# A transformer block's MLP on one core: its last buffers 864 bytes higher, and TensorE's program for the second layer written out

## The chip, the core and the metric

One NeuronCore of a Trainium2 chip runs the whole block in one launch. The metric is the device time of an execution in microseconds (us). TensorE (PE) multiplies, VectorE (DVE), ScalarE (ACT) and GpSimd (POOL) do the elementwise work, and SyncE (SP) issues all DMAs. Each engine has its own program and waits on semaphores that the others raise.

## The reference

For 32 batches of 128 tokens with 576 features, all in float32:

```python
h = modulate(rmsnorm(x, g1, D), scale_msa, shift_msa)
...
x = x + gate_msa[:, None, :] * o
h2 = modulate(rmsnorm(x, g2, D), scale_mlp, shift_mlp)
m = jax.nn.gelu(h2 @ fc1_w.T + fc1_b, approximate=True) @ fc2_w.T + fc2_b
x = x + gate_mlp[:, None, :] * m
return x
```

Attention has 16 heads of 36 features; the hidden layer of the MLP has 2304 features. The shifts, scales and gates come from a small projection of the condition.

## The kernel before

Attention runs first, batch after batch, in `attention_stage`. The MLP (`mlp_stage`) follows on the same engines. Every float32 matrix is split into a high part (`hi`, type fp32r) and the rest (`lo`), and a product is the sum of three matmuls, hi by hi, hi by lo and lo by hi.

**fc1.** The batches go in nine blocks: two blocks of two batches and seven of four (`BLOCKS`). A block has nine steps n (`MP` = 9), a step two tiles t, and `fc1_tile` (L1567) gives a tile 14 matmuls: the weights `w1` are the stationary operand (128 columns, loaded ahead of each matmul), the normed rows the moving one, with 256 columns in blocks of two batches and 512 in blocks of four. Block 0 reads its rows from `h2_hi` and `h2_lo`, which attention wrote; the others read `hb_hi` and `hb_lo`, two buffers in turn (`h_of`). ACT applies GELU (L1589), DVE forms sums of it (L1599 to L1602), and SP stores them to DRAM (`gelu_sums`). Between steps, PE transposes the rows of a coming batch (L1718, 128 columns). fc1's program is written out on all engines.

**fc2.** The batches go in 16 pairs. A pair's product is made with seven products of half-size blocks instead of eight, so the operands are sums: a pair has nine steps k, each with seven products (`PRODUCTS`) of three matmuls with 288 columns at L1780, 21 in a step and 189 in a pair, 3024 in all. Here the stationary operand is `a_hi` or `a_lo` and the moving one the weights `w2`. SP loads `a_lo_raw` six steps ahead (`load_a`), DVE completes it (L1910), ACT makes `a_hi` (L1832, three buffers in turn by k), DVE makes `a_lo` (L1916, six slots in turn: (9 x odd + k) mod 6). Step k uses `w2[k]`. The last three steps of pair 15 are ordered differently (`last_tiles`, L1739).

At the turn of a pair the seven PSUM banks are read out: ACT copies the first product to `p1` (`p1_of`, L1838), DVE forms u2 and u4 from it (`post_a`), then takes the next pair's `a_lo`, and then does the other five (`post_b`; all seven at L1923). In step k = 0 of the next pair each product waits for its bank: the first for `p1_made`, the others for `post` at 7p - 7 + (1, 2, 4, 5, 6, 7) (`bank_free`). The tenth matmul of a pair is the first of the fourth product and waits for the fourth `post`, which is a `u` (u3).

`run_pairs` (L1498) orders the pairs on PE, ACT, DVE and SP alike: pair 0 and pair 15 are written out, and a loop in the engine's own program, with a counter in a register, makes the 14 between in seven turns of an odd and an even pair. In the loop the numbers waited for are worked out in registers.

```python
    def run_pairs(eng, pair):
        pair(0, 0, 0, True, False)
        with eng.Fori(0, PAIRS // 2 - 1) as two:
            pair(2 * two + 1, two, 1, False, False)
            pair(2 * two + 2, two + 1, 0, False, False)
        pair(PAIRS - 1, PAIRS // 2 - 1, 1, False, True)
```

**Places.** The MLP's buffers lie at fixed addresses in each partition of SBUF, counted from `base` by the class `Places`: seven pairs of w1 (9216 bytes each), two w2 buffers (16,128 each), two g buffers (7168 each), three rows of 2560, a tail of 3584, a small area, and then the last ones from `w2_back` on. h2 and the first two w1 pairs lie just below `base` (h2_hi at base - 28,672, h2_lo at base - 23,552). From `w2_back` hang these buffers: w2[2] at `w2_back`; `hb` 1 at `h(1)` = `w2_back` + 16,128 and `hb` 0 at `h(0)` = 20,480 above that; and in their place, once fc1 is done, w2[3] and a_hi[1] (in `h(1)`), a_lo slot 4, a_hi[2], a_lo slot 5 and the results c, p1, u2, u3, u4 (in `h(0)`). a_hi[0] and a_lo slot 3 lie in h2; w2[4] to w2[8] lie where w1 was; a_lo slots 0 to 2 lie in the rows and the tail.

Of the kernel before, what the change touches and what calls it, by code (L numbers as in the profile page):

```python
# [53 lines left out]
PAIRS = B // 2  # L54
# [48 lines left out]
class Places:  # L103
# [29 lines left out]
        return self.tail() + self.C  # L133

    def w2_back(self):
        return self.small() + 160

    def h(self, i):
        return self.w2_back() + self.W2 + (1 - i) * self.H
# [1219 lines left out]
def mlp_stage(nc, ctx, fc1_w, fc1_tail, fc1_bt, fc2_w, gate2_d, gb2_d, x1_d, x1g_d, g_d, out, coef, ident, minus_half,  # L1359
# [107 lines left out]
    def x_plan(blk):  # L1467
        if blk == LAST:
            return []
        first, count = BLOCKS[blk + 1]  # L1470
        steps = ((3, 4, 5), (5, 6, 7)) if blk == 0 else tuple((2 * i, 2 * i + 1, 2 * i + 2) for i in range(count))
        return [(first + i,) + steps[i] for i in range(count)]
# [25 lines left out]
# [5 lines that stand above are left out]
            pair(2 * two + 2, two + 1, 0, False, False)  # L1503
        pair(PAIRS - 1, PAIRS // 2 - 1, 1, False, True)

    def wait_used(eng, p, k):

        if k < 0:
            p, k = p - 1, k + MP
        if k == MP - 1:  # L1510
            eng.wait_ge(prod_done, 7 * p + 7)
        else:
            eng.wait_ge(z_step, (MP - 1) * p + k + 1)

    def a_slot(odd, k):
        return (MP * odd + k) % 6
# [20 lines left out]
    def fc1_tile(pe, blk, n, t):  # L1537

        q = blk * MP + n
        hi, lo, count = h_of(blk)  # L1540
        w_hi, w_lo, w_x, _, _ = w1[n]
        dst = banks_of(blk, n)[t]
        if blk == 0 and t == 0:
            if n < EARLY:
                pe.wait_ge(done.early_split, n + 1)
                pe.wait_ge(done.qk_scaled, 4 * B - 1 + n)
                pe.wait_ge(done.v_left, 4 * B - 1 + n)
                pe.wait_ge(done.h_hi_made, B + 2)
            else:
                pe.wait_ge(w1_hi_made, n - EARLY + 1)  # L1550
            if n == 2:
                pe.wait_ge(done.exp_done, 4 * HG * B)
            if n == 3:
                pe.wait_ge(gelu_done, 4)
        if q >= 4 and t == 0:
            pe.wait_ge(gelu_done, 2 * (q - 1))
        passes = [(w_hi[:, t, k, :], hi[:, k, 0:count, :]) for k in range(KF)]
        passes += [(w_lo[:, t, k, :], hi[:, k, 0:count, :]) for k in range(KF)]
        passes += [(w_x[:, t, :], hi[:, KF, 0:count, :])]
        passes += [(w_hi[:, t, k, :], lo[:, k, 0:count, :]) for k in range(KF)]  # L1560
        passes += [(w_x[:, t, :], lo[:, KF, 0:count, :])]
        for i, (w, a) in enumerate(passes):
            if blk == 0 and n >= EARLY and t == 0 and i == KF:
                pe.wait_ge(w1_split, n - EARLY + 1)
            if (blk, n, t, i) == (0, 0, 0, 2 * KF + 1):
                pe.wait_ge(done.h_split, B + 2)
            ins = nc.tensor.matmul(dst, w, a, start=(i == 0), stop=(i == len(passes) - 1))  # L1567
        ins.then_inc(f_done, 1)
# [41 lines left out]
    def sync(sp):  # L1610
# [74 lines left out]
        def pair(p, half, odd, first, last):  # L1685
            for k in range(MP):
                if not (last and k + 6 >= MP):
                    wait_used(sp, p, k)
                    load_a(p + (k + 6) // MP, odd ^ ((k + 6) // MP), (k + 6) % MP)
                if not first:  # L1690
                    if k in (3, 5):
                        store_out(p - 1, (k - 3) // 2)
                if first and k == 5:
                    sp.wait_ge(g_out[0], 16 * ((STEPS + 1) // 2))
                    sp.wait_ge(g_out[1], 16 * (STEPS // 2))
                if k in (6, 8):
                    load_rows(p, (k - 6) // 2)
# [12 lines left out]
    def tensor(pe):  # L1710
        def x_transposed(b):
            pe.wait_ge(x_scaled, b - 1)
            if b == 2:
                pe.wait_ge(done.o_normed, 4 * B)
            if b >= 3:
                pe.wait_ge(h_made, KT * (b - 2))
            for k in range(KT):
                last = nc.tensor.transpose(x_flat[:, k * P:(k + 1) * P], xin[b % 2][:, k * P:(k + 1) * P], ident[:, :])  # L1718
            last.then_inc(x_t, 1)

        for blk, (first, count) in enumerate(BLOCKS):
            xs = x_plan(blk)
            if blk > 0:
                pe.wait_ge(h_split, first + count - 2)
            for n in range(4 if blk == 0 else 0, MP):
                for t in range(2):
                    fc1_tile(pe, blk, n, t)
                for b, _, t, _ in xs:
                    if n == t:
                        x_transposed(b)  # L1730


        bank_free = (None, 1, 2, 4, 5, 6, 7)

        def product_step(k, odd, i, s, bank):
            _, w_lo, w_hi = w2[k]
            hi, lo = a_hi[k % 3], a_lo[a_slot(odd, k)]
            for j, (a, w) in enumerate(((hi, w_hi), (hi, w_lo), (lo, w_hi))):
                ins = nc.tensor.matmul(acc[:, bank, 0:NH], a[:, s, :], w[:, s, :],  # L1739
                                       start=False, stop=(k == MP - 1 and j == 2))  # L1740
            if k == MP - 1:
                ins.then_inc(prod_done, 1)

        def last_tiles(p, odd):


            pe.wait_ge(a_split, MP * p + MP - 1)
            for i, (s, bank) in enumerate(PRODUCTS[0:3]):
                for k in (MP - 3, MP - 2):
                    product_step(k, odd, i, s, bank)  # L1750
            pe.wait_ge(a_split, MP * p + MP)
            for i, (s, bank) in enumerate(PRODUCTS[0:3]):
                product_step(MP - 1, odd, i, s, bank)
            for i, (s, bank) in enumerate(PRODUCTS[3:]):
                for k in range(MP - 3, MP):
                    product_step(k, odd, i, s, bank)

        def pair(p, half, odd, first, last):
            for k in range(MP):
                if last and k >= MP - 3:  # L1760
                    continue
                if first:
                    pe.wait_ge(w2_split, k + 1)
                pe.wait_ge(a_split, MP * p + k + 1)
                _, w_lo, w_hi = w2[k]
                hi, lo = a_hi[k % 3], a_lo[a_slot(odd, k)]
                for i, (s, bank) in enumerate(PRODUCTS):
                    if k == 0 and not first:
                        if i == 0:
                            pe.wait_ge(p1_made, p)  # L1770
                        else:
                            pe.wait_ge(post, 7 * p - 7 + bank_free[i])
                    if k == 0 and first:
                        if i == 0:
                            pe.wait_ge(x_squared, MADE)
                            pe.wait_ge(h_made, KT * MADE)
                        elif bank < 4:
                            pe.wait_ge(gelu_done, ALL - 2 if bank < 2 else ALL)
                    for j, (a, w) in enumerate(((hi, w_hi), (hi, w_lo), (lo, w_hi))):
                        ins = nc.tensor.matmul(acc[:, bank, 0:NH], a[:, s, :], w[:, s, :],  # L1780
                                               start=(k == 0 and j == 0), stop=(k == MP - 1 and j == 2))
                    if k == MP - 1:
                        ins.then_inc(prod_done, 1)
                if k < MP - 1:
                    ins.then_inc(z_step, 1)
            if last:
                last_tiles(p, odd)

        run_pairs(pe, pair)

    def scalar(act):
        def square_x(b):
# [32 lines left out]
        def a_hi_of(p, half, odd, k, first):  # L1825
            s = a_slot(odd, k)
            act.wait_ge(a_summed, MP * p + k + 1)
            if not (first and k < 3):
                wait_used(act, p, k - 3)
            if first and k == 2:  # L1830
                act.wait_ge(f_done, ALL)
            nc.scalar.activation(a_hi[k % 3][:, :, :], a_f[s][:, :, :], ACT.Copy).then_inc(a_hi_made, 1)  # L1832
# [187 lines left out]
    def gpsimd(pool):  # L2020
        for blk in range(LAST):
            xs = x_plan(blk)
            for n in range(MP):
# [6 lines left out]
                if b is not None:  # L2030
                    pool.wait_ge(row_in[b % 2], 32 * (b // 2 + 1))
                    nc.gpsimd.tensor_tensor(row[b % 2][:, :], row[b % 2][:, :], bias[b % 2][:, :], ALU.add
                                            ).then_inc(biased, 1)

    return MlpPrograms(load_w1, load_x, load_fc1_b, store_g, fc1_tile, w1_hi_of, gelu, w1_lo_of, g_sums, sync, tensor, scalar,
                       vector, gpsimd)

# [36 lines left out]
```

## Time and profile before

| what | before |
|---|---|
| median of 3 runs | 1734.61 us (1730.53 to 1741.16) |
| the profiled execution | 1734.3 us |
| its span, first to last instruction | 1732.5 us |
| granted TensorE clock, mean | 0.994 |
| PE busy | 1697.6 us (98% of the span) |
| DVE, ACT, POOL busy | 1139.4, 957.7, 504.8 us |
| instruction DMA packets | 39 (0.64 MB) |

The profile holds one execution. Attention takes the first half; fc1 runs to about 1318 us and fc2 from there to the end. PE's busy time counts each matmul from its start to a modelled end, and matmuls overlap, so what a matmul costs the path is the distance from its start to the next start.

### The profile page before, as it was taken

To read this page: it belongs to the slowest core of one execution; us is meant where nothing else is said; L and a number is where in the kernel's file an instruction comes from. 1 tells how busy PE (TensorE), PEld (TensorE's weight loads), DVE (VectorE), ACT (ScalarE), POOL (GpSimd) and SP (SyncE) were. 2 spreads that over 40 slices of the span, in tenths; PEclk is the share of its full clock that TensorE was granted. 3 is DMA by queue.
4 is the path that set the end of the run, shared out by engine and by line. 5 is a ranking of instruction groups with operands and counts; after the bars stand their busy time and mean duration, and the time that the engine had idled before them with its cause. 6 is when DMAs were issued, how large, how long until landed. Compare 5 with 4: busy or idle time off the path is not lost.

```text
span 1732.5 us, 35575 instructions
## 1 busy us (share of the span) xinstructions
PE 1697.6 (98%) x11672; PEld 1540.6 (89%) x11672; DVE 1139.4 (66%) x2724; ACT 957.7 (55%) x2165; POOL 504.8 (29%) x740
## 2 busy tenths in 40 slices
PE   6999999999999999999999999999999999999998
PEld 3799999999999999998998888888888999999998
DVE  4788888888888888887633433432336666766676
ACT  4777777777777777776754434443434333333332
POOL 1355555565555555554011111111000000000000
PEclk8999999999999999999999999999999999999999
DMA  9501111111011111023546676666356676666665
GB/s 257 159 29 55 37 45 54 54 54 54 33 49 54 54 54 48 34 70 110 183 167 225 219 241 229 231 224 230 132 186 205 206 221 202 208 218 205 200 217 178
DMA packets 111443, 244.04 MB, mean 141 GB/s; under 512 B 12160, under 2 KB 27276, under 8 KB 111376
## 3 DMA queue, kind: packets, MB, share of 16 engines
q1 hardware_dynamic: 111376, 243.17, 43.7%
q8 instruction: 39, 0.64, 0.1%
q14 instruction: 28, 0.23, 0.0%
HBM read 157.97 MB, written 85.16 MB: 140 GB/s over the span
## 4 chain that ended last, share of the span: by engine, by line
PE 94%; DVE 2%; DMA 1%; ACT 1%; SPq 1%; issue 1%; DVEq 0%; ACTq 0%
PE acc L1567 27%; PE acc L1780 22%; PE q_ps L661 20%; PE y_ps L722 7%; PE pt_ps L691 3%; PE ts_ps L681 3%; PE ts_ps L673 2%; PE tk_ps L673 2%; PE o_ps L697 1%; PE y_ps L599 1%; PE y_ps L641 1%; PE y_ps L709 1%; PE acc L1718 1%; PE o_ps L699 1%; DMA ada<-ada_b_dram 1%
## 5 line engine op out<-in xcount | busy, mean ns | idle before, releaser
L1303 POOL TENSOR_TENSOR rpow<-ssg,minus_half 128x8 f32<-128x8 f32 x128 | 221.9, 1734 | 320.6 <-DVE ssg L1200 320.6
L1780 PE MATMUL acc<-w_hi,a_hi 128*128 128x288 f32 x987 | 292.9, 297 | 4.0 <-DVE a_lo L1916 3.8
L1780 PE MATMUL acc<-w_hi,a_lo 128*128 128x288 f32 x987 | 291.4, 295 | 0.0
L1780 PE MATMUL acc<-w_lo,a_hi 128*128 128x288 f32 x987 | 291.1, 295 | 0.0
L1832 ACT ACTIVATE a_hi<-a_lo_raw 128x896 fp32r<-128x896 f32 x144 | 137.0, 952 | 218.1 <-PE acc L1780 217.3
L1589 ACT ACTIVATE g<-acc,fc_b 128x512 f32<-128x512 f32 (+1 forms) x162 | 101.9, 639 | 247.4 <-PE acc L1567 241.6
L897 ACT ACTIVATE pr<-ts_ps,neg_max 128x128 f32<-128x128 f32 x512 | 145.5, 367 | 97.5 <-DVE neg_max L1151 97.4
L1780 PEld LDWEIGHTS acc<-w_hi,a_hi 128*128 128x128 f32 x987 | 185.9, 188 | 7.6 <-issue 4.4
L1599 DVE TENSOR_TENSOR g<-g 128x256 f32<-128x256 f32 (+1 forms) x81 | 31.9, 394 | 237.9 <-ACT g L1589 237.9
L1780 PEld LDWEIGHTS acc<-w_lo,a_hi 128*128 128x128 f32 x987 | 185.7, 188 | 0.0
L1780 PEld LDWEIGHTS acc<-w_hi,a_lo 128*128 128x128 f32 x987 | 185.7, 188 | 0.0
L1916 DVE TENSOR_TENSOR a_lo<-a_lo_raw,a_hi 128x896 fp32r<-128x896 f32 x144 | 156.5, 1087 | 16.8 <-ACT a_hi L1832 15.9
L1567 PE MATMUL acc<-hb_hi,w_hi 128*128 128x512 f32 (+1 forms) x576 | 152.0, 386 | 0.3 <-DVE hb_lo L1890 0.3
L1567 PE MATMUL acc<-hb_hi,w_lo 128*128 128x512 f32 (+1 forms) x576 | 150.0, 382 | 0.0
L1567 PE MATMUL acc<-hb_lo,w_hi 128*128 128x512 f32 (+1 forms) x576 | 149.8, 382 | 0.0
L661 PE MATMUL q_ps<-wq_lo,h_hi 128*128 128x432 f32 x512 | 149.5, 374 | 0.0
L1140 DVE SCALAR_TENSOR_TENSOR pt_lo<-pt_ps,pt_hi 128x512 f16<-128x512 f32 x128 | 87.6, 684 | 81.5 <-ACT pt_hi L905 81.5
L661 PE MATMUL q_ps<-wq_hi,h_hi 128*128 128x432 f32 x512 | 132.3, 380 | 7.5 <-DVE wq_x L1028 6.6
L1567 PEld LDWEIGHTS acc<-hb_lo,w_hi 128*128 128x128 f32 x576 | 104.9, 189 | 22.8
L1567 PEld LDWEIGHTS acc<-hb_hi,w_lo 128*128 128x128 f32 x576 | 104.8, 188 | 22.8
L947 ACT ACTIVATE qs<-ts_ps 108x512 fp32r<-108x512 f32 x128 | 76.6, 598 | 84.3 <-PE ts_ps L673 84.3
L1567 PEld LDWEIGHTS acc<-hb_hi,w_hi 128*128 128x128 f32 x576 | 102.6, 188 | 21.7 <-DVE hb_lo L1890 0.5
(202 smaller groups left out, 3868.7 us busy)
## 6 DMA issues: line engine op xcount, KB each, us to landing
a_lo_raw<-gelu_sums SPq DMA_DIRECT2D x144, 384.0 KB, 3.3
gelu_sums<-g SPq DMA_DIRECT2D x63, 768.0 KB, 4.0
xin<-x_dram SPq DMA_DIRECT2D x32, 288.0 KB, 2.9
xres<-x_dram SPq DMA_DIRECT2D x32, 288.0 KB, 3.2
gate<-gate_msa_rows SPq DMA_DIRECT2D x32, 288.0 KB, 4.0
x_after_attention<-x SPq DMA_DIRECT2D x32, 288.0 KB, 2.1
row<-x_after_attention SPq DMA_DIRECT2D x32, 288.0 KB, 4.4
bias<-gated_fc_bias_rows SPq DMA_DIRECT2D x32, 288.0 KB, 4.7
```

The lines of the kernel that those rows point to most:

```text
L661: ins = nc.tensor.matmul(q_ps[:, g % 2, 0:GC], a[:, k * P:(k + 1) * P], mov, start=(n == 0), stop=(n == 13))
L673: ins = nc.tensor.transpose(dst[0:ST, i * T:(i + 1) * T].bitcast(F32R), stack[:, c:c + ST], ident_r[:, :])
L722: ins = nc.tensor.matmul(y_ps[:, c, 0:NH], a[:, k * P:(k + 1) * P], mov, start=(n == 0), stop=(n == 13))
L897: nc.scalar.activation(pr[:, i * T:(i + 1) * T], ts_ps[:, i * T:(i + 1) * T], ACT.Exp, bias=neg_max[:, i:i + 1]).then_inc(exp_done, 1)
L947: nc.scalar.activation(qs[0:ST, :], ts_ps[0:ST, :], ACT.Copy).then_inc(stack_read, 1)
L1140: nc.vector.scalar_tensor_tensor(out=pt_lo[:, :], in0=pt_ps[:, :], scalar=P_SCALE, in1=pt_hi[:, :], op0=ALU.mult, op1=ALU.subtract).then_i ...
L1303: nc.gpsimd.tensor_tensor(rpow[:, :], ssg[:, :], minus_half[:, :], ALU.pow).then_inc(qk_pow, 1)
L1567: ins = nc.tensor.matmul(dst, w, a, start=(i == 0), stop=(i == len(passes) - 1))
L1589: nc.scalar.activation(g[q % 2][:, 0:pairs, 2 * t:2 * t + 2, :].rearrange("p a s t -> p a (s t)"), banks_of(blk, n)[t].rearrange("p (a s) ...
L1780: ins = nc.tensor.matmul(acc[:, bank, 0:NH], a[:, s, :], w[:, s, :], start=(k == 0 and j == 0), stop=(k == MP - 1 and j == 2))
L1832: nc.scalar.activation(a_hi[k % 3][:, :, :], a_f[s][:, :, :], ACT.Copy).then_inc(a_hi_made, 1)
L1916: nc.vector.tensor_tensor(a_lo[s][:, :, :], a_f[s][:, :, :], a_hi[k % 3][:, :, :].bitcast(F32), ALU.subtract).then_inc(a_split, 1)
```

## The change

`w2_back` returns an address 864 bytes higher (1024 instead of 160 above the small area), and with it move all buffers that hang from it. And PE's fc2 program no longer comes from `run_pairs` but from `every_pair`, which writes out all 16 pairs with Python numbers in place of registers; ACT, DVE and SP keep `run_pairs`.

```diff
     def w2_back(self):
-        return self.small() + 160
+        return self.small() + 1024
...
+    def every_pair(eng, pair):
+
+        for p in range(PAIRS):
+            pair(p, p // 2, p % 2, p == 0, p == PAIRS - 1)
+
...
-        run_pairs(pe, pair)
+        every_pair(pe, pair)
```

## Rows read from the trace of the kernel before

**Rows 1.** The chain that ended last: shares of the span by engine, by line.

```profile
PE 94%; DVE 2%; DMA 1%; ACT 1%; SPq 1%; issue 1%; DVEq 0%; ACTq 0%
PE acc L1567 27%; PE acc L1780 22%; PE q_ps L661 20%; PE y_ps L722 7%; PE pt_ps L691 3%; PE ts_ps L681 3%; PE ts_ps L673 2%; PE tk_ps L673 2%; PE o_ps L697 1%; PE y_ps L599 1%; PE y_ps L641 1%; PE y_ps L709 1%; PE acc L1718 1%; PE o_ps L699 1%; DMA ada<-ada_b_dram 1%
```

**Rows 2.** Windows: stretch, us, busy by engine (instructions), clock, DMA share, GB/s.

```profile
892.00:1318.50 426.50, 426.50 (x1886) 344.46 (x1887) 149.35 (x323) 174.12 (x326) 59.25 (x56) 1.00 0.63 212
1333.90:1724.50 390.60, 390.43 (x2915) 387.38 (x2916) 264.19 (x444) 135.79 (x154) 0.00 (x0) 1.00 0.67 207
```

**Rows 3.** Chain in order of time, fc2: start us, us, what.

```profile
1374.75 25.34 PE acc L1780 x189
1400.09 50.62 PE acc L1780 x378
1450.72 50.59 PE acc L1780 x378
1501.32 50.63 PE acc L1780 x378
```

**Rows 4.** Timeline of weight loads (PEld): start, us, what, idle before.

```profile
1476.00 0.19 PEld L1780 LDWEIGHTS acc<-w_hi,a_hi 128*128 128x128 f32 x1 [0.16 <-DVE u L1923]
...
1501.32 0.19 PEld L1780 LDWEIGHTS acc<-w_hi,a_hi 128*128 128x128 f32 x1 [0.24 <-DVE u L1923]
...
1703.77 0.19 PEld L1780 LDWEIGHTS acc<-w_hi,a_hi 128*128 128x128 f32 x1 [0.15 <-DVE u L1923]
```

**Rows 5.** Timelines of ACT and DVE at the start of pair 7.

```profile
1497.85 0.41 ACT L1838 ACTIVATE p<-acc 128x288 f32<-128x288 f32 x1 [2.31 <-PE acc L1780]
...
1499.45 1.08 DVE L1916 TENSOR_TENSOR a_lo<-a_lo_raw,a_hi 128x896 fp32r<-128x896 f32 x1
1500.45 0.45 DVE L1923 TENSOR_TENSOR c<-u,acc 128x288 f32<-128x288 f32 x1
1500.82 0.45 DVE L1923 TENSOR_TENSOR u<-u,acc 128x288 f32<-128x288 f32 x1
```

**Rows 6.** DMA queues and issues, 1330 to 1400 us, then 1400 to 1700 us.

```profile
q1 hardware_dynamic: 5472, 13.57, 63.7%
q8 instruction: 4, 0.07, 0.3%
...
q1 hardware_dynamic: 25525, 62.81, 67.9%
issues: line engine op xcount, KB each, median us to landing
a_lo_raw<-gelu_sums SPq DMA_DIRECT2D x106, 384.0 KB, 3.3
```

**Rows 7.** Chain in order of time, fc1 blocks 0, 1 and 2, and transposes.

```profile
845.87 6.71 PE acc L1567 x56
...
867.07 6.57 PE acc L1567 x56
873.64 0.55 PE acc L1718 x5
...
919.59 13.12 PE acc L1567 x56
```

**Rows 8.** Timeline of PE: starts of k = 1, 6 and 7, pairs 7 and 8.

```profile
1503.00 0.30 PE L1780 MATMUL acc<-w_hi,a_hi 128*128 128x288 f32 x1
...
1516.94 0.29 PE L1780 MATMUL acc<-w_hi,a_hi 128*128 128x288 f32 x1
...
1519.74 0.30 PE L1780 MATMUL acc<-w_hi,a_hi 128*128 128x288 f32 x1
...
1528.29 0.30 PE L1780 MATMUL acc<-w_hi,a_hi 128*128 128x288 f32 x1
...
1542.26 0.29 PE L1780 MATMUL acc<-w_hi,a_hi 128*128 128x288 f32 x1
...
1545.02 0.29 PE L1780 MATMUL acc<-w_hi,a_hi 128*128 128x288 f32 x1
```

**Rows 9.** Instructions that read or write a_hi: ns minimum, median, maximum.

```profile
L1832 ACT ACTIVATE a_hi<-a_lo_raw x144: 931/953/957, 1312.6 to 1719.7; 128x896 fp32r<-128x896 f32 x144
L1916 DVE TENSOR_TENSOR a_lo<-a_lo_raw,a_hi x144: 1079/1085/1094, 1316.2 to 1720.7; 128x896 fp32r<-128x896 f32 x144
```

## The prediction

> **What bounds the kernel now.** I read the page first: the chain of work that ended last is TensorE (PE) for 94% of the span, and its two largest lines are fc1's matmul at L1567 (27%) and fc2's at L1780 (22%) [rows 1]. The reader is to see that whatever the change does must show in the spacing of matmuls or in a gap between them. Next the windows by stage: in the 426.5 us of fc1's seven blocks of four batches PE is busy for all 426.50 us, and in 390.6 us of fc2 for 390.43 us, with the clock granted at 1.00, which is the 2.4 GHz level [rows 2]. So there is no idle time to win; only spacing is left, and the busy time of one matmul (297 ns) hides it, since matmuls overlap. The spacing is in the chain in order of time: each turn of fc2's loop is one piece of 378 matmuls in 50.59 to 50.63 us, 133.9 ns each [rows 3].
>
> **Part one, TensorE's fc2 program written out.** It removes from PE's queue seven turns of a loop (branch, counter, sums for the values waited for) and adds nothing to any other engine; ScalarE (ACT), VectorE (DVE) and SyncE keep their loops. No wait is added or dropped, no DMA is issued by PE, and the order of the 3024 matmuls stays. What can it win? If the branch cost time, a gap would stand between turns. The pieces of rows 3 follow one another to 0.02 us. They are cut only because in each odd pair the weight load of the tenth matmul sits idle for 0.24 us until DVE's step `u` of the pair before [rows 4]. That step starts at 1500.82 and takes 0.45 us, so it ends at 1501.27 and the load starts at 1501.32; before it stand ACT's copy `p` and DVE's own queue [rows 5]. So the one gap in a turn is set by ACT and DVE, whose programs do not change. Pair 15 shows what PE written out *together with* ACT and DVE is like, as all three have it outside their loops: its gap is 0.15 us, that of an even pair in the loop 0.16 us [rows 4]. The most that writing out could win is therefore 7 x (0.24 - 0.15) = 0.6 us, and if all these gaps went, 7 x 0.24 + 8 x 0.16 = 3.0 us. I take 0, because the releaser is DVE in both kinds of pair; bounds -3.0 and 0.
>
> What it adds is code. In 1330 to 1400 us, with two pairs outside the loop and the loop's first turn, the instruction queue moved 4 packets in 70 us, one every 17.5 us; in 1400 to 1700 us the DMA view lists no instruction queue at all [rows 6]. Written out, the pairs 3 to 14 (12 x 25.3 = 304 us) need some 304 / 17.5 = 17 packets more. One packet is about 0.3% x 16 engines x 70 us / 4 = 0.84 us, for which one of 16 engines is busy, so the data loads lose nothing that counts: they land in 3.3 us [rows 6] and are issued six steps of 2.8 us ahead. PE itself loses nothing if a packet is asked for ahead. The first turn, fetched as it ran, says so: its second half takes 25.34 us for 189 matmuls, and a later turn 50.6 / 2 = 25.3 [rows 3]. So does fc1, which is written out. I take 0; the dear end is a rival below.
>
> The Trainium skill (Runtime: NRT & Kernel Launch, "Instruction fetch mechanics") says that a taken branch whose target lies outside the fetched window stalls for a fetch, and that kernels prefer unrolling for this. By that rule each turn would pay a fetch and the change would win it; rows 3 and 6 show neither a gap nor a fetch in the loop, so the trace does not agree for a body of this size.
>
> **Part two, buffers up by 864 bytes.** 864 is 13.5 x 64. Counted from `base`, the offset of `w2_back` goes from 122,528 (1914 x 64 + 32) to 123,392 (1928 x 64). Every other buffer that fc1's and fc2's matmuls read lies at a multiple of 64 from `base` already. So before the change the moved ones (both `hb` buffers, w2 2 and 3, a_lo 4 and 5, a_hi 1 and 2) are 32 bytes out of step with the rest, and afterwards all are in step. What does step do to PE? Two places show both kinds.
>
> *fc1.* Block 0 reads h2 (in step with w1), block 1 reads hb (out of step) with the same weights and 256 columns: 56 matmuls take 6.71 us in block 0 and 6.57 us in block 1, 119.8 against 117.3 ns [rows 7]. So being in step costs 2.5 ns there. Block 1 has 252 matmuls (9 x 2 x 14): +0.6 us. The 7 x 252 = 1764 matmuls of 512 columns run at 13.12 us for 56, 234.3 ns [rows 7]; none is in step today. Bounds: +2.1%, the same share, is 4.9 ns or +8.7 us; the same 2.5 ns is +4.4 us; below nothing, the best in-step ratio of fc2 (next paragraph, -1.1% of 413 us) is -4.6 us. I take 0 for them. The reason: a weight load goes with each matmul, and the transposes of 128 columns come at 0.55 us for five, 110 ns each, however short they are [rows 7]; a matmul of 256 columns is close to that floor, and a load that is a little slower shows. At 512 columns the load has 234 ns.
>
> The Trainium skill (TensorE: Matmul & The Clock Gate, "Step-by-step: what each phase is for") says that the weight load has a read port of its own and takes no read bandwidth from the running matmul. By that rule step is worth nothing anywhere and this part is 0; rows 7 differ from it by 2.5 ns at 256 columns.
>
> *fc2.* Steps k = 0 and 6 of a pair use only buffers in step, the other seven are mixed: 7 x 21 x 16 = 2352 matmuls are touched. Mixed steps k = 1 to 5 take 1542.26 - 1528.29 = 13.97 us in pair 8 and 1516.94 - 1503.00 = 13.94 us in pair 7, for 105 matmuls: 133.0 and 132.8 ns. The in-step k = 6 takes 2.76 and 2.80 us for 21: 131.4 and 133.3 ns [rows 8]. So step is worth -1.5 to +0.4 ns a matmul, -3.5 to +0.9 us in all; halfway, -0.5 ns, gives -1.2 us, and I take that.
>
> The other engines touch the moved buffers too. ACT's 144 splits write three a_hi buffers of both residues in 931 to 957 ns, and DVE's 144 take 1079 to 1094 ns [rows 9]; both wait for PE, so they count as 0. Attention (the first 866 us) reads none of it.
>
> **Sum.** 0 (program) + 0.6 (block 1) + 0 (512 columns) - 1.2 (fc2) = -0.6 us. The profiled execution took 1734.3 us, of which 1732.5 is the span and 1.8 lies around it; it stands 0.3 under the median of 1734.6. Both give 1733.7 to 1734.0; I say 1734.0.
>
> **Rivals.**
> *In step is dear in fc1 too.* The 512-column matmuls lose 2.5 to 4.9 ns: 1734 + 4.4 to 8.7 = 1738 to 1743 us. For it: block 0 is the only fc1 in step and is slower. Against: fc2's in-step matmuls of 288 columns aren't. 17%.
> *Everything at its best.* -3.0 (all gaps) - 4.6 - 3.5 = -11 us: 1723. For it: the pair-8 rate; against it, pair 7 in the same step, and gaps set by DVE. 8%.
> *The fetch stalls PE (the slower side).* Place: fc2 from pair 3 on. If PE asks for its next packet only at the end of the last one, 17 packets cost 0.84 us each, +14 us (1748), or, at the 3.3 us in which a data load lands, +56 us (1790). It is over 1% from 1.02 us a packet. For it: DMA is at 0.67 there and the code is new; against it, the first turn, which was fetched the same way beside the same loads, at full rate. 6%.
> *The loop's turns do pay.* By a fetch at each of seven back-jumps, 7 x 3.3 = 23 us would come back: 1711. No row shows a gap to pay for it. 3%.
> That the written-out program does not change what it is aimed at (the wait is DVE's) is the forecast itself: 66%.
>
> **How the numbers follow.** About 1% (17 us) is what a measurement of this kernel can tell from no change, as three runs of before spread from 1730.5 to 1741.2. The range from 1727 to 1746 holds the forecast with that spread and the first rival; it leaves out 8 + 6 + 3 = 17%. Faster by over 1% is the last rival alone, 0.03; slower by over 1% the fetch, 0.06; within 1% the rest, 0.91.
>
> **What would show it.** Right: each two pairs of fc2 still a piece of some 50.4 us with the same DVE-released load in it, 17 or so more instruction packets spread through fc2 and no gap beside them, fc1's 512-column pieces at 13.1 us for 56, block 1 at 6.7 us. Wrong: 13.2 us or more for 56 in fc1, the odd pairs' 0.24 us gone with nothing else changed, or gaps every 17.5 us in fc2.

## The result, and the profile after

The changed kernel takes 1720.74 us, the median of 8 runs (1719.14 to 1728.61), against 1734.66 us before (8 runs): the ratio is 0.9925, with a 95% interval from 0.9902 to 0.9948. That is 13.9 us less, where 0.6 us less was forecast and the stated range ended at 1727. The profiled execution took 1719.14 us, its span 1717.3 us.

Where did the time go? First the chain in order of time after the change (start us, us, what), to be read against [rows 3, 7]:

```profile
865.18 6.71 PE acc L1572 x56
...
904.10 12.74 PE acc L1572 x56
...
917.38 12.75 PE acc L1572 x56
...
1361.13 25.22 PE acc L1785 x189
1386.36 50.43 PE acc L1785 x378
1436.79 50.38 PE acc L1785 x378
1487.18 50.38 PE acc L1785 x378
```

L1572 is fc1's matmul (L1567 before) and L1785 fc2's (L1780). The first line is block 1, with 256 columns: 6.71 us for 56, where it was 6.57. The next two are blocks of four batches, with 512 columns: 12.74 us, where it was 13.12 [rows 7]. This is the gain. One piece of 56 is 0.38 us shorter, and there are 1764 / 56 = 31.5 of them, so 12.0 us; a matmul takes 227.5 ns from start to start instead of 234.3. Block 1 gives back 252 / 56 x 0.14 = 0.6 us. Two pairs of fc2 take 50.38 to 50.43 us instead of 50.59 to 50.63, eight times some 0.21 us, 1.7 us. Together 13.1 us. The profiled executions differ by 15.2 us; of the rest, 1.9 us lie ahead of block 1 (its piece starts at 865.18 instead of 867.07). The change touches nothing there, and no run tells where they come from.

The second part of the change shows too, and does nothing to the path. The timeline of weight loads, the DMA view of the whole execution, and a line of that view for 1400 to 1700 us:

```profile
1461.95 0.19 PEld L1785 LDWEIGHTS acc<-w_hi,a_hi 128*128 128x128 f32 x1 [0.16 <-DVE u L1928]
...
1487.18 0.19 PEld L1785 LDWEIGHTS acc<-w_hi,a_hi 128*128 128x128 f32 x1 [0.24 <-DVE u L1928]
```

```profile
q1 hardware_dynamic: 111376, 243.17, 44.1%
q8 instruction: 56, 0.92, 0.2%
...
q8 instruction: 18, 0.29, 0.4%
```

The load of the tenth matmul still idles 0.16 us in an even pair and 0.24 us in an odd one, until DVE's `u` [rows 4]. The instruction queue moved 56 packets instead of 39, 18 of them in 1400 to 1700 us, where the loop had none [rows 6], and the pieces of fc2 above follow one another without a gap.

### The profile page after: what moved, and what is told of

It is laid out like the page before. It is cut to its first block, busy times and chain, and to the rows that moved or that the text cites. A ratio compares the mean times of both kernels' runs of the same rounds, so it can differ in the third digit from the quotient of the medians.

```text
span 1717.3 us, 35364 instructions
## 1 busy us (share of the span) xinstructions
PE 1683.3 (98%) x11672; PEld 1537.5 (90%) x11672; DVE 1138.0 (66%) x2724; ACT 958.0 (56%) x2165; POOL 507.2 (30%) x740
## 4 chain that ended last, share of the span: by engine, by line
PE 94%; DVE 2%; DMA 1%; ACT 1%; issue 1%; SPq 1%; DVEq 0%; ACTq 0%
PE acc L1572 27%; PE acc L1785 22%; PE q_ps L661 20%; PE y_ps L722 7%; PE pt_ps L691 3%; PE ts_ps L681 3%; PE ts_ps L673 2%; PE tk_ps L673 2%; PE o_ps L697 1%; DMA ada<-ada_b_dram 1%; PE y_ps L641 1%; PE y_ps L599 1%; PE y_ps L709 1%; PE acc L1723 1%; PE o_ps L699 1%
## 5 line engine op out<-in xcount | busy, mean ns | idle before, releaser
L1785 PE MATMUL acc<-w_hi,a_hi 128*128 128x288 f32 x987 | 293.3, 297 | 3.9 <-DVE a_lo L1921 3.7
L1785 PE MATMUL acc<-w_lo,a_hi 128*128 128x288 f32 x987 | 290.3, 294 | 0.0
L1785 PE MATMUL acc<-w_hi,a_lo 128*128 128x288 f32 x987 | 290.1, 294 | 0.0
L1785 PEld LDWEIGHTS acc<-w_hi,a_hi 128*128 128x128 f32 x987 | 185.5, 188 | 7.6 <-issue 4.4
L1785 PEld LDWEIGHTS acc<-w_lo,a_hi 128*128 128x128 f32 x987 | 185.8, 188 | 0.0
L1785 PEld LDWEIGHTS acc<-w_hi,a_lo 128*128 128x128 f32 x987 | 185.7, 188 | 0.0
L1572 PE MATMUL acc<-hb_hi,w_hi 128*128 128x512 f32 (+1 forms) x576 | 149.4, 381 | 0.2 <-DVE hb_lo L1895 0.2
L1572 PE MATMUL acc<-hb_hi,w_lo 128*128 128x512 f32 (+1 forms) x576 | 146.6, 376 | 0.0
L1572 PE MATMUL acc<-hb_lo,w_hi 128*128 128x512 f32 (+1 forms) x576 | 146.3, 376 | 0.0
L1572 PEld LDWEIGHTS acc<-hb_hi,w_lo 128*128 128x128 f32 x576 | 104.5, 188 | 20.1
L1572 PEld LDWEIGHTS acc<-hb_lo,w_hi 128*128 128x128 f32 x576 | 104.5, 188 | 19.8
L661 PE MATMUL q_ps<-wq_hi,h_lo 128*128 128x432 f32 x512 | 121.5, 359 | 0.0
```

What stands on the lines that cost most here:

```text
L661: ins = nc.tensor.matmul(q_ps[:, g % 2, 0:GC], a[:, k * P:(k + 1) * P], mov, start=(n == 0), stop=(n == 13))
```

## The experiments

### Which of the two parts it is

The first kernel takes the addresses alone, the second the written-out program alone.

```diff
-        return self.small() + 160
+        return self.small() + 1024
```

> The kernel before with the last buffers 864 bytes higher and TensorE's loop kept. Theory A (the whole gain is fc1's 512-column spacing, which follows the place of its moving operand): 512-column pieces of 56 matmuls at 12.7 us instead of 13.1, block 1's 256-column pieces at 6.7, two pairs of fc2 at some 50.4 us in one piece, and the total 13 to 14 us under before, the same as the changed kernel. Rival B (writing out TensorE's program brings the gain, for instance by what is fetched or queued): no gain here, 13.1 us a piece.

Measured: 1722.03 us, ratio 0.9926 (0.9909 to 0.9944) against before.

```diff
-        run_pairs(pe, pair)
+        every_pair(pe, pair)
```

> The kernel before with TensorE's fc2 program written out and all buffers where they were. Theory A: the same time as before within 2 us, pieces of 13.1 us for 56 in fc1 and 50.6 us for two pairs of fc2. Rival B: 10 us or more faster.

Measured: 1736.1 us, ratio 1.001 (0.9997 to 1.0022). The chains, addresses alone first (added lines shift the numbers: fc1 is L1567, L1568 or L1572 in what follows, fc2 L1780 or L1785):

```profile
867.99 6.71 PE acc L1567 x56
...
906.91 12.74 PE acc L1567 x56
...
1490.05 50.42 PE acc L1780 x378
```

```profile
870.83 6.58 PE acc L1572 x56
...
909.78 13.11 PE acc L1572 x56
...
1455.13 50.65 PE acc L1785 x378
```

With the addresses alone all three pieces are those of the changed kernel, with the loop kept; with the program alone they are those of before. Theory A holds, B falls: the addresses carry all of it.

### Which residue

The prediction had judged by the residue modulo 64. Two kernels (both with the loop) move the last buffers by 32 bytes, into step modulo 64, and by 64 bytes, out of step as before. Only the number after `small()` changes: 192 and 224.

> The kernel before with the last buffers 32 bytes higher: w2_back at 192 above the small area, so 0 modulo 64 from base but not modulo 128. Theory A1 (the residue modulo 64 decides): as with 864 bytes, 512 columns at 227 ns (12.7 us for 56), 256 at 120. Rival A2 (a coarser residue decides, 128 up to 512): another spacing than 227.

> The kernel before with the last buffers 64 bytes higher: 32 modulo 64 from base still, but another residue modulo 128, 256 and 512 than before. Theory A1: as before, 512 columns at 234 ns (13.1 us for 56), 256 at 117. Rival A2: something else.

Chains of the first and of the second:

```profile
868.16 6.37 PE acc L1567 x56
...
906.36 13.07 PE acc L1567 x56
```

```profile
871.32 6.63 PE acc L1567 x56
...
903.12 13.06 PE acc L1567 x56
```

A1 falls. In step modulo 64, the 512-column matmuls still take 13.07 / 56 = 233.4 ns, nearly the old spacing, and those with 256 columns 113.8 ns, less than either kernel had shown (1732.02 and 1729.93 us in all, one run each, as for every kernel from here to the last two). If a residue decides, it is a coarser one. The next two ask which: 256 and 640 above the small area.

> w2_back at 256 above the small area: the distance of hb from base is 0 modulo 128 and 256, and 256 modulo 512. Theory C1 (the distance between weights and moving operand modulo 128 or 256 decides): 512 columns at 227 ns, 256 at 120, as with 864 bytes. Rival C2 (modulo 512 decides, one weight load being 512 bytes): another spacing.

> w2_back at 640: the distance is 0 modulo 128, 128 modulo 256 and 512. If the distance modulo 128 decides: 227 and 120 ns. If modulo 256 or 512 decides: another spacing.

```profile
870.20 6.71 PE acc L1567 x56
...
909.08 12.74 PE acc L1567 x56
```

```profile
878.58 6.71 PE acc L1567 x56
...
916.84 13.02 PE acc L1567 x56
```

At 256 bytes the pieces are the changed kernel's (1724.18 us); at 640, which is 128 modulo 256, the 512-column piece is 13.02 to 13.06 us (1727.2 us). Of the residues asked for, 256 is the one that fits, and C1 holds for 256: 256 and 1024 bytes above the small area, both 0 modulo 256, give the same pieces. Three more runs fill in the rest of its steps of 32 bytes (288, 320 and 352 above the small area).

> The kernel before with the last buffers 128 bytes higher: distance 32 modulo 256. By the residues seen so far (0: 227.3 ns at 512 columns, 128: 232.7, 160: 234.2, 192: 233.4, 224: 233.3) some 233 ns; if the spacing grows with the distance from 0, less than 233.

> The kernel before with the last buffers 160 bytes higher: distance 64 modulo 256. Some 233 ns at 512 columns; if the spacing grows with the distance from 0, less.

> The kernel before with the last buffers 192 bytes higher: distance 96 modulo 256. Some 233 ns at 512 columns.

```profile
879.69 6.55 PE acc L1567 x56
...
904.24 13.07 PE acc L1567 x56
```

```profile
878.19 6.60 PE acc L1567 x56
...
915.98 12.83 PE acc L1567 x56
```

```profile
879.49 6.71 PE acc L1567 x56
...
904.20 13.07 PE acc L1567 x56
```

All eight, as ns from start to start (a piece by 56; the distance is that of hb from the weights, modulo 256):

| distance | 512 columns | 256 columns | kernel |
|---|---|---|---|
| 0 | 227.5 | 119.8 | changed; 96 bytes up |
| 32 | 233.4 | 117.0 | 128 bytes up |
| 64 | 229.1 | 117.9 | 160 bytes up |
| 96 | 233.4 | 119.8 | 192 bytes up |
| 128 | 232.5 to 233.2 | 119.8 | 480 bytes up |
| 160 | 234.3 | 117.3 | before |
| 192 | 233.4 | 113.8 | 32 bytes up |
| 224 | 233.2 | 118.4 | 64 bytes up |

The time does not grow with the distance, so that guess falls; 0 and 64 stand out for 512 columns, 192 for 256 columns, and 0 is the best of the first and among the worst of the second. The totals (1731.33, 1721.8 and 1732.11 us for the last three) follow the 512 columns.

### Distance or address, and from what

Is it the distance between two buffers, or the address of the moving operand? Two kernels put 32 bytes of room ahead of all of the kernel's buffers; one keeps the 864 bytes, so that every distance stays, the other takes 32 off again for hb, so that hb lies where the changed kernel has it and the weights do not.

```diff
+        keep_sb("room", [P, 8], F32)
         coef = keep_sb("coef", [P, 4, KT, B], F32)
...
-        return self.small() + 160
+        return self.small() + 1024
```

> The 864 bytes, and the whole of the kernel's SBUF 32 bytes higher, so that all distances stay and all addresses change. Theory D1 (the distance between buffers decides): 227 and 120 ns. Rival D2 (the address of the moving operand itself decides): not 227; if 32 modulo 64 is what helps, 234 and 117.

```profile
873.70 6.71 PE acc L1568 x56
...
905.37 12.74 PE acc L1568 x56
```

The second has 992 in place of 1024.

> The whole SBUF 32 bytes higher with w2_back at 992: hb lies at the address that it has in the changed kernel, and the weights of fc1 lie 32 bytes higher than there. Theory D1 (distance): not 227 and 120 ns; something like the 233 to 234 of the shifts tried. Rival D2 (moving operand's own address): 227 and 120 ns.

```profile
873.91 6.63 PE acc L1568 x56
...
905.71 13.06 PE acc L1568 x56
```

With all distances kept and all addresses changed, the pieces are the changed kernel's (1720.41 us). With hb's own address kept and the distance 224, they are those of the other kernel with distance 224, 64 bytes up, to the last digit (1732.51 us). D1 holds: the distance decides.

The room moved the g buffers and the rows as well as the weights. The last of these kernels splits fc1's own steps: hb stays where the changed kernel has it, steps 0 and 1 keep their weights, and the weights of steps 2 to 8 and the buffers above them, up to the small area, go up by 32.

```diff
     def w1(self, n):
-        return self.base + (n - EARLY) * self.W1
+        return self.base + 32 + (n - EARLY) * self.W1
...
     def w2_front(self, i):
-        return self.base + self.ROWS * self.W1 + i * self.W2
+        return self.base + 32 + self.ROWS * self.W1 + i * self.W2
...
     def w2_back(self):
-        return self.small() + 160
+        return self.small() + 992
```

> hb where the changed kernel has it (distance to the weights of steps 0 and 1 unchanged, 0 modulo 256), and the weights of steps 2 to 8 of fc1, with the buffers between them and the small area, 32 bytes higher (distance 224 modulo 256). Theory W (the weight load of one matmul and the moving operand of its neighbour meet): in each block of four batches steps 0 and 1 run at 227 ns a matmul and steps 2 to 8 at the 233.3 ns of the run with 64 bytes. Rival V (another buffer's reads or writes meet hb, those of the GELU sums for instance): all nine steps alike.

```profile
931.93 13.06 PE acc L1567 x56
945.53 19.23 PE acc L1567 x84
965.31 13.06 PE acc L1567 x56
```

The piece of 84 at 945.53 is step 8 of one block and steps 0 and 1 of the next. Step 8 is half of a piece of 56, 6.53 us, which leaves 19.23 - 6.53 = 12.70 us for steps 0 and 1: 226.8 ns a matmul. Steps 2 and 3 follow with 13.06 us, 233.2 ns. In one block, with the same moving operand, the same GELU and stores around it, the spacing goes by the place of the weights. The steps do not differ by themselves: in the kernel before, the same piece takes one and a half times the 13.12 us of a piece of 56.

```profile
946.91 19.68 PE acc L1567 x84
```

Block 0 of the run with the weights moved says the same with another buffer and 256 columns:

```profile
844.73 6.63 PE acc L1567 x56
```

Its rows lie in h2, at distance 0 from these weights in the kernel before and at 224 here: 6.63 us for 56, where it was 6.71 [rows 7]. That is what `hb` gave at distance 224. V falls, and what W foresaw came; that the load of one matmul meets the read of its neighbour is W's reason and is not shown.

### Does the rule go further?

In attention's QKV product the normed rows are the weights and wq moves, 432 columns. Room of 32 bytes ahead of `h_hi`, in the changed kernel, changes that distance in all four groups.

```diff
+        sb("room", [P, 8], F32)
         h_hi = sb("h_hi", [P, 2, DX], F32R)
```

> The changed kernel with 32 bytes of room ahead of attention's h_hi, so that all attention buffers from there on move by 32 bytes. In the QKV product (432 columns at L661) h is the weight and wq the moving operand; the distance modulo 256 of the four groups g was 224, 160, 96, 32 and becomes 192, 128, 64, 0. If the distance decides here as in fc1: groups 2 and 3 (distance 64 and 0) at 191 to 193 ns a matmul instead of 199 and 197, groups 0 and 1 some 196 to 197, and 896 x 5.5 ns = 5 us less than the changed kernel. If the rule is fc1's alone (512 columns): 194 to 199 in all four, and no gain.

> The changed kernel again, beside the run with attention's buffers moved: 1720 to 1722 us.

Measured: 1718.39 us (ratio to before 0.9913, 0.9895 to 0.9931) against 1721.53 us for the changed kernel beside it (0.9933, 0.9915 to 0.9951). Pieces of the chain in attention, the changed kernel first, the one with the room second:

```profile
405.88 1.61 PE q_ps L661 x8
407.83 1.94 PE y_ps L722 x14
```

```profile
404.89 1.61 PE q_ps L662 x8
406.86 1.92 PE y_ps L723 x14
```

The expected 5.5 ns a matmul in two groups did not come: eight QKV matmuls take 1.61 us in both, and fourteen of the projection (288 columns, whose distances the room changes too) 1.92 instead of 1.94. The medians differ by 3.1 us, but the two intervals overlap (0.9915 to 0.9931). It is the fastest median of the study, but not shown to be faster than the changed kernel. If all 64 pieces of the projection are 0.02 us shorter, that is an estimated 1.3 us. fc1's gain at distances 0 and 64 did not come with QKV's 432 columns.

## Why the prediction was wrong, step by step

**The program written out** was priced at 0, with at most 3.0 us to win. It measures 1.001 (0.9997 to 1.0022) by itself, which is -0.5 to +3.8 us: right within that, and for the reason given, since the only wait in a turn is DVE's and is still there at 0.16 and 0.24 us. The 17 packets forecast came, 56 against 39, and cost nothing that the chain shows. Their rate had been read from a stretch that was said to hold two pairs outside the loop; only pair 0 lies there, as pair 15 is the last. What the Trainium skill (Runtime: NRT & Kernel Launch, "Instruction fetch mechanics") says of a taken branch whose target lies outside the fetched window would have made this part a gain if the loop's jumps were such branches; the run with it alone shows none.

**Block 1** was priced at +0.6 us and measured +0.6 us. The size came right by luck. The two blocks compared lay at the distances 0 and 160, and 864 bytes happened to lead to 0; the kernel 32 bytes up is in step modulo 64 too and takes 6.37 us for 56, which would have been 4.5 x (6.37 - 6.57) = -0.9 us.

**fc2's steps** were priced at -1.2 us within -3.5 to +0.9 and measured -1.7; the addresses alone give it, at 50.42 us for two pairs. Here too step modulo 64 does not decide. The kernel 160 bytes up has all these buffers in step as well, and its pieces are nearly those of before:

```profile
1438.62 50.54 PE acc L1780 x378
1489.16 50.59 PE acc L1780 x378
```

**The 512-column matmuls** are the step that failed: "I take 0 for them", with bounds of -4.6 and +8.7 us. They measured -12.0 us, outside both ends. Two things were wrong in it. The first is the unit. Step was judged modulo 64, because the two places in the trace that could be compared differed in that; but 32 bytes up are in step modulo 64 as well and give 233.4 ns. The move by 864 bytes happened to reach distance 0 modulo 256, which no 512-column row of before had. The second is the transfer from 256 to 512 columns. The table shows that the two have no common order: distance 0 is the best for one and among the worst for the other. So the one pair of rows that I had, 119.8 against 117.3 ns, said nothing of the sign at 512, and the reason for 0 (a weight load that has 234 ns has time enough) was not a bound. The lower bound, -4.6 us, was fc2's best ratio at 288 columns carried over to 512, and nothing in the trace of before held the 512 columns to it.

The first rival ("in step is dear in fc1 too") fell for the same reason. The fetch that stalls TensorE and the turns of the loop that pay fell by the runs of each part alone. "Everything at its best" (1723) is nearest to the measured time, but not by its terms: the gaps that it took away stayed, and -12.0 us stands where it had -4.6.

What stays open is why. Shown is that in fc1 the place of the weights against the moving operand, with residues told apart modulo 256 bytes, changes the spacing of the matmuls. The Trainium skill (TensorE: Matmul & The Clock Gate, "Step-by-step: what each phase is for") says that the weight load has a read port of its own and takes no read bandwidth from the running matmul. Taken alone it would make the place of the weights worth nothing; with the weights of seven steps moved, a matmul differs by 6.4 ns. Whether the two reads meet, and why the order differs by the number of columns, no run here tells.

## What to carry to other kernels

Where TensorE is busy without a gap, as in fc1 [rows 2], its matmuls' spacing is the time, and that spacing is read from starts, not from busy time. The place of the buffers is then worth a sweep: the distance between weights and moving operand in steps of 32 bytes over 256, with the number of columns that the kernel uses. A residue that helps one shape may cost another, and QKV's 432 columns did not answer at all, so the sweep is made on the shape that holds the time.

## What the runs showed that I had not expected

A move of 96 bytes, with no instruction changed, takes 12 us out of fc1 (0.38 us a piece, 31.5 pieces). The spacing of one and the same matmul, 128 x 128 by 512 in fp32r at the full granted clock, ranges from 226.8 to 234.3 ns by address alone, and that with 256 columns from 113.8 to 119.8 ns. It repeats: two kernels with different addresses and the same distance gave the same pieces to 0.01 us.
